# Expert outputs scattered with addition, keys normalised earlier, weights split inside running loops

## The diff under test

- The mixture's stored result is multiplied by its gate ahead of the store, and the store adds to an array in memory that holds one row for each token and is first filled with `xs`. The end of the mixture fetches that array alone. Each scattered row carries its gate beside its number.
- In the first attention's heads the norm of sequence b+3 stands late in the body of b, where that of b+2 stood at its start; the loop over eight sequences is written out. The block loop of the mixture is written out in more places.
- The second attention's weights are loaded in 16 pieces and split during blocks 16 to 23 (one each) and 30 to 33 (two each), into the places of experts 0 and 1. Its buffers take the places of the other experts. Its contexts are loaded ahead of the layer norm.
- The second feed-forward's weights are loaded at the start of the second attention and split in the last sequence but one.
- In the second attention the products with the values stand two heads' steps further back, with eight buffers for the transposed shares in place of four.

```diff
@@ experts
...
-                    nc.gpsimd.indirect_dma_start(m.outs, bass.IndirectOffsetOnAxis(dest[u][:, :], 0), out_t[u][:, :],
-                                                 None).then_inc(s["stored"][u], 16)
+                    nc.gpsimd.indirect_dma_start(m.outs, bass.IndirectOffsetOnAxis(dest[u][:, 0:1].bitcast(mybir.dt.uint32), 0),
+                                                 out_t[u][:, :], None, compute_op=ALU.add).then_inc(s["stored"][u], 16)
...
+                sp.wait_ge(s["added"], BATCH)
+                sp.dma_start(m.tokens, xs[:, :, :]).then_inc(s["kept"], 16)
...
-                    for k in range(TOP):
-                        tokens = m.outs[1 + k * TOK:1 + (k + 1) * TOK, :].rearrange("(q b) d -> q b d", b=BATCH)
-                        sp.dma_start(gathered[:, k, some, :], tokens[:, some, :]).then_inc(s["fetched"][c], 16)
+                    sp.dma_start(xs[:, some, :], m.tokens[:, some, :]).then_inc(s["fetched"][c], 16)
...
+                    v.tensor_scalar(out_t[u][:, :], out_t[u][:, :], dest[u][:, 1:2], None, ALU.mult).then_inc(s["b_out"], 1)
...
-                    dve.wait_ge(s["fetched"][b // CB], 16 * TOP)
-                    for k in range(TOP):
-                        wait(dve, s["combined"], TOP * b + k)
-                        v.scalar_tensor_tensor(xs[:, b, :], gathered[:, k, b, :], m.gate[k][:, b:b + 1], xs[:, b, :],
-                                               ALU.mult, ALU.add).then_inc(s["combined"], 1)
...
+                    dve.wait_ge(s["fetched"][b // CB], 16)
+                    v.bn_stats(g.stats[:, b, :], xs[:, b, :]).then_inc(s["measured"], 1)
...
+                    for i in a1_pieces(j):
+                        act.wait_ge(s["b_down"], 14 * (i // 8 + 1))
+                        act.wait_ge(s["a1_raw"][i % 2], a1_landed(g, a1, i))
+                        nc.scalar.activation(a1_piece(a1, i)[0], a1.raw[i % 2], ACT.Copy,
+                                             scale=W_SCALE).then_inc(s["a1_hi"], 1)
...
+                        v.scalar_tensor_tensor(lo, a1.raw[i % 2], W_SCALE, hi, ALU.mult, ALU.subtract).then_inc(s["a1_lo"], 1)
...
+    t.beside = {16 + i: (i,) for i in range(8)}
+    t.beside.update({30 + i: (8 + 2 * i, 9 + 2 * i) for i in range(4)})
@@ attention0_heads
...
-                    if ahead2:
-                        norm(b + 2)
...
                         o_lo(b - 1)
+                    if b + 3 < HALF:
+                        norm(b + 3)
+                    if past(b):
                         residual(b - 1)
@@ attention1
...
-        layernorm(g, ln, s_w, measured=True)
...
+        layernorm(g, ln, *first, s_bo, keep=m.xn[0:NQ, :, 0:D], measured=True)
...
-        Y_AT, EXPS_AHEAD = 4, 3
+        Y_AT, EXPS_AHEAD = 6, 3
...
+                        if h % 2 == 0 and h >= 4:
+                            values(b, u, (h - 4) // 2)
...
-                        if h % 2 and h > 1:
-                            values(b, u, (h - 3) // 2)
...
+                        if isinstance(b, int) and b == BATCH - 2 and h % 2 == 0:
+                            ffn_hi(h // 2)
...
-                    split_lo(dve, 0, 3)
...
-                    split_lo(dve, 3, 4)
@@ ffn1
...
-        layernorm(g, ln, s_w, measured=True)
+        layernorm(g, ln, measured=True)
...
-                split_hi(act)
...
-                split_lo(dve)
```

More of the change, by code:

```diff
@@ L131, in build @@
         start(g)
[L132 to L140, removed]
+        m = mixture_buffers(g, stack)
+        attention0(g, "ln0", m)
+        f = ffn1_buffers(g, stack)
+        w2_hi = sbuf(g, stack, "m_w2_hi", [P, E, 2 * QUARTER], F16)
+        with ExitStack() as wide:
+            w2_lo = sbuf(g, wide, "m_w2_lo", [P, E, 2 * QUARTER], F16)
+            m.w1, m.w2 = pair(g, wide, "m_w1", [P, E, 2 * QUARTER]), (w2_hi, w2_lo)
+            a1 = attention1_weights(m)
+            mixture(g, "ln1", m, a1)
+            renew_semaphores(g)
+            ffn1_homes(g, f, m)
+            attention1(g, "ln2", m, a1, f)
+        ffn1(g, "ln3", f)
 def take_semaphore(g, name):
@@ L342, in products, with context_buffers @@
     return ((x[0], w[0]), (x[0], w[1]), (x[1], w[0]))
-def context_buffers(g, where, name, raws=2):
+def context_buffers(g, where, name, raws=2, again=None):
     c = Named()
@@ L354, in context_buffers @@
     c.st = [sbuf(g, where, f"{name}_ctx_st{u}", [P, NK], F16) for u in range(2)]
-    c.loaded = [g.sem(f"{name}_ctx_loaded{u}") for u in range(raws)]
+    c.loaded = again.loaded if again else [g.sem(f"{name}_ctx_loaded{u}") for u in range(raws)]
+    c.loads_done = 32 if again else 16
     c.hi_done, c.lo_done, c.passed = (g.sem(f"{name}_ctx_{n}") for n in ("hi", "lo", "passed"))
@@ L558, in attention0_queries, with keys_values_buffers @@
     return q
-def keys_values_buffers(g, where, half):
-    c = context_buffers(g, where, f"a0kv{half}", HALF)
+def keys_values_buffers(g, where, half, again=None):
+    c = context_buffers(g, where, f"a0kv{half}", HALF, again)
     c.loads = []
@@ L728, in loop @@
             before()
[L729 to L735, removed]
+            for b in range(HALF):
+                body(b, b % 2, b + 1 < HALF, b + 2 < HALF)
         with g.block() as block:
@@ L1024, in mixture_buffers @@
     m.table = sbuf(g, where, "m_table", [NQ, BLOCKS], mybir.dt.int32)
-    m.rows = nc.dram_tensor("m_rows", (BLOCKS * P, D + 1), F32).ap()
-    m.outs = nc.dram_tensor("m_outs", (1 + TOP * TOK, D), F32).ap()
-    m.xn = sbuf(g, where, "m_xn", [P, BATCH, D + 1])
+    m.rows = nc.dram_tensor("m_rows", (BLOCKS * P, D + 2), F32).ap()
+    m.outs = nc.dram_tensor("m_outs", (P + TOK, D), F32).ap()
+    m.tokens = m.outs[P:P + TOK, :].rearrange("(q b) d -> q b d", b=BATCH)
+    m.xn = sbuf(g, where, "m_xn", [P, BATCH, D + 2])
     m.out_t = [sbuf(g, where, f"m_out{u}", [P, D]) for u in range(2)]
@@ L1054, in mixture_buffers, with mixture @@
     return m
-def mixture(g, ln, m):
+def mixture(g, ln, m, a1):
     with ExitStack() as here:
-        m.w1, m.w2 = (pair(g, here, n, [P, E, 2 * QUARTER]) for n in ("m_w1", "m_w2"))
         attention0_norm(g, m)
@@ L1321, in experts @@
         room = lambda first, n: flat[:, first * D:(first + n) * D]
-        xb = [flat[:, 2 * i * D:2 * i * D + D + 1] for i in range(2)]
+        xb = [flat[:, 2 * i * D:2 * i * D + D + 2] for i in range(2)]
         br = [room(4 + 2 * i, 2) for i in range(2)]
@@ L1326, in experts @@
         number = m.xn[0:NQ, :, D:D + 1].bitcast(mybir.dt.uint32)
[L1327 to L1331, removed]
+        share = m.xn[0:NQ, :, D + 1]
+        dests = flat[:, D + 4:D + 4 + 2 * BLOCKS].rearrange("p (j n) -> p j n", n=2)
+        dest = [flat[:, D + 128 + 2 * i:D + 130 + 2 * i] for i in range(2)]
         rest = 2 * QUARTER + 2 * PIECE
@@ L1357, in late_pieces, with loop, a1_pieces @@
             return late.get(j, ()) if isinstance(j, int) else ()
-        def loop(eng, body, whole=lambda: None):
-            for j in range(PEELED):
-                body(j, j % 2)
[L1363 to L1367, removed]
+        RUNS = ((PEELED, 16), (24, 30))
+        def loop(eng, body, whole=lambda: None, end=BLOCKS):
+            at = 0
+            for first, stop in RUNS:
+                for j in range(at, first):
+                    body(j, j % 2)
+                if at == 0:
+                    whole()
+                with eng.Fori(first // 2, stop // 2) as turn:
+                    for u in range(2):
+                        body(turn * 2 + u, u)
+                at = stop
+            for j in range(at, end):
+                body(j, j % 2)
+        def a1_pieces(j):
+            return a1.beside.get(j, ()) if isinstance(j, int) else ()
         def is_last(j):
@@ L1389, in own_load, with a1_load @@
                                      ).then_inc(s["own"][u], 16)
+                def a1_load(i):
+                    wait(sp, s["a1_lo"], i - 1)
+                    for dst, src in a1_piece_loads(g, a1, i):
+                        sp.dma_start(dst, src).then_inc(s["a1_raw"][i % 2], 16)
                 def body(j, u):
@@ L1421, in _ @@
                     raw_load(n)
[L1423 to L1429, removed]
+                sp.wait_ge(s["added"], BATCH)
+                sp.dma_start(m.tokens, xs[:, :, :]).then_inc(s["kept"], 16)
+                loop(sp, body, lambda: sp.wait_ge(m.w_lo, N_PIECES), BLOCKS - 2)
+                for i in a1_pieces(BLOCKS - 2):
+                    a1_load(i)
                 for u in range(2):
@@ L1672, in body @@
                         piece_lo(g, dve, m, n)
+                    for i in a1_pieces(j):
+                        hi, lo = a1_piece(a1, i)
+                        dve.wait_ge(s["a1_hi"], i + 1)
+                        v.scalar_tensor_tensor(lo, a1.raw[i % 2], W_SCALE, hi, ALU.mult, ALU.subtract).then_inc(s["a1_lo"], 1)
                 dense_output(BATCH - 3)
@@ L1691, in _, with attention1_weights @@
-                dve.wait_ge(s["combined"], TOP * BATCH)
```

(82 more changed lines are left out.)

117 lines of the change are left out of this document (63 added, 54 removed).

## The computation

```python
# L0 attention: 16 heads of 16, L2-normalised queries and keys, residual, layer norm
Qp = query @ Wq + bq;  K = _l2norm(key @ Wk + bk);  V = value @ Wv + bv;  Q = _l2norm(Qp)
attn = softmax(Q K^T * SCALE);  out = (attn V) @ Wo + bo
x = out + Qp;  return (x - mu) / sqrt(var + LN_EPS) * ln_gamma + ln_beta
# L0 feed-forward: mixture of 8 experts (top 2), beside a dense expert
rp = softmax(x @ Wr + br);  gp = softmax(t @ Wg + bg)
vals, idx = top_k(gp, 2);  vals = vals / sum(vals)
h = relu(t W1[e] + b1[e]);  eo = h W2[e] + b2[e]
moe = sum_e cw[t, e] * eo[t, e];  dense = relu(x @ D1 + d1b) @ D2 + d2b
return rp[..., 0:1] * moe + rp[..., 1:2] * dense
# L1 attention: 16 heads of 64
q = query @ w_q;  k, v = split(context @ w_kv);  return softmax(q k^T * SCALE) v @ w_out + b_out
# L1 feed-forward: 256 -> 1024 -> 256 with a piecewise-linear, quantised GELU
```

## The kernel as it stood

| | |
|---|---|
| median of three runs | 1487.53 us (1484.63 to 1490.49) |
| the profiled execution | 1486.37 us, span 1484.6 us |
| TensorE (PE) busy | 1243.3 us, 84% |
| VectorE (DVE) busy | 985.7 us, 66% |
| ScalarE (ACT) busy | 797.8 us, 54% |
| GpSimd (POOL) busy | 250.7 us, 17% |
| DMA | 110.25 MB, mean 74 GB/s |
| last block of the mixture to first product of the second attention | 684 to 738 us |
| second attention's loop (PE busy 100% of it) | about 760 to 1300 us |

### Its profile

One profiled execution on the slowest core, in us unless ns is written; L12 is line 12 of the kernel. 1 busy time (PEld: TensorE's weight loads), 2 busy tenths in 40 slices (PEclk: granted clock), 3 DMA queues, 4 the chain that ended last, 5 costly groups with the idle time before them and its releaser, 6 DMA issues. The chain is left out here.

```text
span 1484.6 us, 35373 instructions
## 1 busy us (share of the span) xinstructions
PE 1243.3 (84%) x12272; PEld 928.7 (63%) x12273; DVE 985.7 (66%) x2202; ACT 797.8 (54%) x2034; POOL 250.7 (17%) x263
## 2 busy tenths in 40 slices
PE   2978679836788999994289999999999999986785
PEld 2645445525787888883257777777777777763565
DVE  5834373467885655554767777777777777756998
ACT  2565337634685444441345555555555555556885
POOL 0244224440540111111100000000000000000133
PEclk9979888976999999997599999999999999996887
DMA  8411211111685755554400000000000000001000
GB/s 234 104 36 40 89 33 31 40 37 36 199 247 182 261 216 212 216 214 140 137 22 12 12 12 11 10 10 10 10 10 10 10 10 0 1 1 61 1 25 25
DMA packets 52314, 110.25 MB, mean 74 GB/s; under 512 B 5786, under 2 KB 28068, under 8 KB 51732
## 3 DMA queue, kind: packets, MB, share of 16 engines
q1 hardware_dynamic: 49012, 100.84, 21.2%
q0 software_dynamic: 3216, 8.28, 1.6%
HBM read 50.78 MB, written 14.71 MB: 44 GB/s over the span
## 5 line engine op out<-in xcount | busy, mean ns | idle before, releaser
L1982 ACT ACTIVATE a_pT<-psum 125x336 f32<-125x336 f32 x256 | 115.1, 450 | 145.2 <-PE psum L1897 145.0
L2031 DVE TENSOR_REDUCE a_max<-psum 112x2 f32<-112x750 f32 x128 | 119.9, 937 | 65.3 <-PE psum L1886 65.3
L1974 ACT ACTIVATE a_p<-psum,a_max 112x375 f32<-112x375 f32 x256 | 146.4, 572 | 8.0 <-DVE a_max L2031 6.9
L1584 ACT ACTIVATE m_xn<-psum,m_b 128x128 f32<-128x128 f32 x280 | 79.9, 368 | 119.8 <-PE psum L1511 116.0
L1897 PE MATMUL psum<-ident,a_p 112*125 112x112 f32 x768 | 137.1, 287 | 6.1 <-DVE a_p L2041 4.6
L1897 PEld LDWEIGHTS psum<-ident,a_p 112*125 112x125 f32 x768 | 110.1, 188 | 36.0 <-DVE a_p L2041 7.6
L2041 DVE TENSOR_SCALAR a_p<-a_p,a_recips 112x375 f32<-112x375 f32 x256 | 112.2, 440 | 5.0
L1813 POOL TENSOR_TENSOR a_base<-xs,a_bo 112x256 f32<-112x256 f32 x16 | 13.6, 853 | 529.7 <-DVE xs L2058 529.7
L841 ACT ACTIVATE a0h_p<-psum 125x896 f32<-125x896 f32 x96 | 86.4, 923 | 29.3 <-PE psum L931 29.0
L1967 ACT ACTIVATE a_kT_hi<-psum 128x375 f16<-128x375 f32 x128 | 62.1, 486 | 73.7 <-PE psum L1869 73.7
L1911 PE MATMUL psum<-a_pT,a_v 125*64 125x112 f32 x1536 | 101.7, 268 | 0.0
(11 more groups left out here) (303 smaller groups left out, 3796.7 us busy)
## 6 DMA issues: line engine op xcount, KB each, us to landing
m_raw<-m_w_in SPq DMA_DIRECT2D x64, 256.0 KB, 3.7
m_raw<-m_w_hi SPq DMA_DIRECT2D x18, 512.0 KB
m_raw<-m_w_lo SPq DMA_DIRECT2D x18, 512.0 KB
xT_hi<-m_w_hi SPq DMA_DIRECT2D x17, 512.0 KB, 2.9
xT_lo<-m_w_lo SPq DMA_DIRECT2D x17, 512.0 KB, 3.9
a0h_vb<-a_v SPq DMA_DIRECT2D x16, 421.9 KB
a0kv_ctx<-ctx_in SPq DMA_DIRECT2D x16, 375.0 KB, 7.5
a_ctx<-ctx_in SPq DMA_DIRECT2D x16, 375.0 KB, 3.0
```

The costliest lines, as they stand in the source:

```text
L1584: last = nc.scalar.activation(br[half][:, f * P:(f + 1) * P], psum[:, 2 * u + half, f * P:(f + 1) * P], ACT.Relu, bias=m.b1[:, e, half * H ...
L1974: nc.scalar.activation(pf[h % P_BUFS][:, :], psum[0:NQ, h % 4, 0:NK], ACT.Exp, bias=neg_max[h // 2 % 4][:, h % 2:h % 2 + 1], accum_out=sum ...
L1982: nc.scalar.activation(pT[h % T_BUFS][:, :], ps_pt, ACT.Copy).then_inc(s["p_out"], 1)
L2031: v.tensor_reduce(neg_max[h // 2 % 4][:, :], psum[0:NQ, first:first + 2, 0:NK], AX.X, ALU.max, negate=True).then_inc(s["max"], 1)
```

## Forecast, written ahead of the run

The prediction had the change act at four places where TensorE waits, products unchanged and attention's loop bound by TensorE. It summed 15 + 10 + 2 + 4 + 8 - 5 - 1.5 = 32 us less: 1456 us, range 1438 to 1474.

## Measured

The kernel now needs 3.0% less time.

The changed kernel takes 1442.36 us (median of four runs, 1441.56 to 1443.40) against 1486.42 us of the kernel before: a ratio of 0.9702, 95% interval 0.9683 to 0.9721, or 44 us less.

The account below looks back on a forecast made before the run.

Parts of the forecast that it names:

- The combine: Between expert blocks and second attention: fetching one array with only 16 statistics left ends near 700 us, removing 15 us.
- The adding store: End of the mixture: it reads and writes, 1 to 2 us more; in the blocks a slower store fits 4.87 us idle.
- one way to be slower: Expert blocks: adding stores over 7 us stretch 35 blocks by more than a microsecond each, about 1495 us; chance of slower 0.03.
- The second attention's weights: Start of second attention: splitting moves beside the blocks; waits of about 10 us go, some 2 us with the output weights.
- The feed-forward's weights: Before the feed-forward's first tile: 2.38 us of waiting and 4.50 us of splitting, only the first half waited for; 4 us.
- The heads: First attention's heads: normalising keys one batch further ahead returns about 8 us of TensorE's 14.1 us in 6 waits.
- The cost of 5 us in the blocks: Residual's copy competes with weight loads in the first blocks; unrolled code and extra work per block cost a little: 5 us.
- The second attention's loop: Attention's own loop stays bound by TensorE, busy all the time; no term for it in the sum.

## Afterwards

### Why the prediction was right in its direction and reasons, and too small by a quarter

The forecast was 32 us less, a time of 1456 us; measured were 44 us less, 1442.36 us. The main cause of the 44 us is serial work of VectorE and ScalarE between stages, during which TensorE waited, that now runs during stages bound by TensorE or is not done at all. With the combine, the two splittings and the heads' norm and loop put back together the kernel took 1482.92 us, a ratio of 0.9984 to the kernel before, while the changed kernel has 0.9702.

- **The combine, 15 us forecast.** It was said that the fetch of two results per token and the combine stand alone on the path, and that one fetch with statistics ends near 700 us. Right: the last statistics end 17.4 us after the last block's result, which by the times of the kernel before is 700.9 us. From the last block's result to the layer norm's first step 34.0 us became 19.4 us, 14.6 us less, the cost of the adding store already taken off. With only the combine put back the kernel took 1455.76 us, 14.0 us more by its ratio to the kernel before.
- **The adding store, 1 to 2 us at the end forecast, and hidden in the blocks.** Right, though no row stood behind the 1 to 2 us. From the last block's result to the fetch it takes 6.5 us, 1.5 us more than in the kernel before, and 2.5 us more than with the addition alone taken out. Without the addition the blocks took 1.2 us less, where kernels with the same block code differ by 2.0 us among themselves. The forecast named one way to be slower: that the stores, each of which waits for the one before, take over 7 us and stretch the blocks. They took 5.7 us from issue to landing under the blocks' other traffic (2.4 us without addition, and 3.1 us from the last store of the kernel before to the fetch), and a block takes about 6 us. It held by less than the forecast thought; the row that it took its slack from, 4.87 us idle between two stores, said how long GpSimd waited for VectorE, and not how long an adding store takes.
- **The second attention's weights, 12 us forecast.** Right: 7.7 us up to the first product and 5.0 us from there to the loop, 12.7 us. With the splitting put back behind the layer norm the kernel took 1455.80 us; TensorE waited 8.89 us for weights and then 6.92 us for the context that VectorE splits behind them, though the contexts were still loaded early.
- **The feed-forward's weights, 4 us forecast.** Right for the stretch: 21.4 us from the last residual to the first tile became 17.0 us, and 20.3 us with the splitting back. In time that kernel, 1445.23 us, is not clearly apart from the changed one: the intervals of their ratios overlap (0.9710 to 0.9770 and 0.9683 to 0.9721).
- **The heads, 8 us forecast.** The mechanism was right and the whole came out larger: 10.4 us. The wait of TensorE for normalised keys had been read from 150 us on, 14.1 us, which leaves out the first half; both halves together have 27.0 us in 12 waits, of which 16.9 us remain. With the norm alone put back the heads ended at 310.6 us, against 302.5 us in the changed kernel and 304.0 to 304.9 us in three kernels with the same heads whose clock rose as late as in the kernel before. So 5.7 to 6.6 us are the norm's, less than the 8 us forecast; 2.3 us came with the written-out loop, which the forecast had as a cost, and some 2 us with a clock that rose earlier (granted 0.78 from 86 to 90 us, against 0.50 in the kernel before), which the forecast did not have and whose cause is open. A sequence took 11.05 us before, 10.56 us written out, and 9.68 us with the early norm as well.
- **The cost of 5 us in the blocks was the step that failed.** It was said that the residual's copy, unrolled code and the extra work per block cost a little; the 5 us had no row behind them. No such cost was seen: the stretch from the last residual of the heads to the blocks got 2.3 us shorter and the blocks 1.3 us shorter, although ScalarE and VectorE do 16 more passes each there. ScalarE is busy in 49% and VectorE in 65% of the blocks' time, TensorE in 95%. Neither of the two small gains is clear of the spread between kernels with the same code there (154.2 to 157.8 us, and 212.4 to 214.4 us). With the four pieces and the heads' loop put back, the blocks with their loop written out took 209.7 us, against 214.1 us before. Of the 12 us between forecast and measurement 8.6 us are this term (5 us expected, 3.6 us won) and 2.4 us the heads.
- **The second attention's loop, no change forecast, as TensorE is busy all the time.** The sum nearly holds, 1.3 us longer, and the reason does not. Over ten sequences the same 3341 products took 362.1 us before and 357.5 us after, with a granted clock of 1.00 in both and TensorE busy 100% and 99%: a fully busy TensorE had room for 0.46 us a sequence. The loop's first residual came 5.8 us later against its first transposes, some 3.2 us of it by a fallen clock (see below), and its last stretch took 21.2 us in place of 19.7 us. That these gains and losses nearly cancel is luck.

### What to carry to other kernels

Look between the stages: where the busiest engine is idle, list what the others do meanwhile, and ask for each piece whether it depends on the stage that just ended. Weights never do, so their preparation can run beside a stage bound by another engine, if places come free there. A norm that one engine computes for the next round can go ahead of the operation that waits longest, and a sum of scattered results can be left to the store if the store's own round trip, measured under the traffic of that stage, is shorter than the stage's period (here 5.7 us and about 6 us). A stage in which the busiest engine is recorded as busy all the time can still be shortened, so its period is worth reading as well as its busy share. And the same code differed by up to 3.6 us in a stretch from kernel to kernel, so a cost or gain of 1 us there needs more than one profile.

### What the runs showed of the hardware that was not expected

An indirect store of 128 rows of 1 KB with addition has three times the packets of a plain one for the same bytes: 128 of 1024 bytes and 16 of 4 bytes, where the plain store has 32 of 4096 bytes and 16 of 4. It costs GpSimd 1.59 us to issue in place of 0.96 us, lands 5.7 us after its issue in place of 2.4 us, and the last one took 3.80 us from issue to the next fetch in place of 2.38 us.

A short idle stretch of TensorE was followed by a low clock. The windows of the kernel after, at the start of the second attention's loop (length, busy time of PE, PEld, DVE, ACT, POOL with counts, granted clock, DMA share, GB/s):

```profile
720.00:724.00 4.00, 3.98 (x26) 2.25 (x24) 2.84 (x5) 0.00 (x0) 0.94 (x2) 1.00 0.00 0
724.00:726.40 2.40, 0.00 (x0) 0.00 (x0) 1.93 (x5) 1.78 (x6) 0.00 (x0) 0.93 0.00 0
726.40:730.00 3.60, 3.56 (x26) 2.72 (x27) 1.70 (x4) 1.01 (x3) 0.00 (x0) 0.50 0.01 2
730.00:735.00 5.00, 5.00 (x35) 3.65 (x33) 2.34 (x6) 2.97 (x9) 0.00 (x0) 0.71 0.00 0
735.00:740.00 5.00, 5.00 (x61) 3.77 (x59) 3.68 (x10) 3.71 (x11) 0.00 (x0) 1.00 0.02 3
```

After 2.4 us without a product the granted clock is 0.50 (1.2 GHz) for 3.6 us and 0.71 on average for 5 us more, in all some 3.2 us of clock lost (3.6 x 0.50 + 5.0 x 0.29). The kernel before had a pause at the same point and kept 1.00 from 765 to 770 us:

```profile
760.00:765.00 5.00, 5.00 (x32) 3.01 (x29) 3.45 (x6) 0.00 (x0) 0.83 (x2) 1.00 0.00 0
765.00:770.00 5.00, 2.54 (x37) 1.91 (x33) 4.53 (x6) 2.78 (x9) 0.11 (x1) 1.00 0.00 2
```

The same pause, 2.4 to 2.6 us, stands there in all eight kernels. The granted clock behind it is 0.50 to 0.60 in the five that split the attention's weights beside the blocks, and 1.00 in the three that split them behind the layer norm (the kernel before, the one with that splitting put back, and the one with everything put back). The loop took 571.1 us with the drop and 567.0 us with that splitting alone put back, so the drop takes back some of what the moved splitting won. Why the pause cost the clock in one arrangement and not in the other was not tried.

At the start of the attention it was the other way round: the granted clock was at its full level 4 us after the first product at 701.8 us, and 11 us after the first product at 738.1 us in the kernel before, where the first products stood apart with waits of several us between them. The Trainium skill, "TensorE: Matmul & The Clock Gate", Part 1, says that "the default state is throttled, and activity releases the throttle"; both starts agree with it.
